# Key and value loads of an image in fifteen transfers by strips, spread over 26 steps

**Profiler page.** One profiled execution on the slowest core, in us unless ns is written; L12 is line 12 of the kernel. 1 busy time (PEld: TensorE's weight loads), 2 busy tenths in 40 slices (PEclk: granted clock), 3 DMA queues, 4 the chain that ended last, 5 costly groups with the idle time before them and its releaser, 6 DMA issues.

```text
span 5345.3 us, 207378 instructions
## 1 busy us (share of the span) xinstructions
PE 4539.0 (85%) x68754; PEld 3141.5 (59%) x68754; DVE 3450.0 (65%) x7969; ACT 3255.1 (61%) x6282; POOL 2752.0 (51%) x9656
## 2 busy tenths in 40 slices
PE   2388888988889898888988889898888988889888
PEld 1165565655656565665656656565665656666564
DVE  2266666766667666666766767566666766667675
ACT  1156656666665766656665665656666575666656
POOL 1245555554555645555564555545555464555563
PEclk9589999999999999999999999999999999999999
DMA  1334343333423343343333433343343333334311
GB/s 55 97 96 107 78 109 83 101 88 93 110 72 107 83 106 98 87 113 75 98 86 95 113 79 104 78 105 95 85 120 73 107 80 102 102 78 112 85 36 33
DMA packets 626836, 484.61 MB, mean 91 GB/s; under 512 B 483792, under 2 KB 613968, under 8 KB 615536
## 3 DMA queue, kind: packets, MB, share of 16 engines
q10 hardware_dynamic: 335360, 205.62, 17.3%
q1 hardware_dynamic: 290416, 265.73, 16.9%
HBM read 262.38 MB, written 208.73 MB: 88 GB/s over the span
## 4 chain that ended last, share of the span: by engine, by line
PE 51%; DMA 16%; ACT 9%; DVE 7%; issue 6%; DVEq 4%; ACTq 3%; SPq 2%; POOL 2%; POOLq 0%
PE ps L988 11%; DMA max_d<-tr 11%; PE ps L1002 8%; PE ps L1019 8%; PE ps L881 4%; PE ps L938 4%; DMA xin<-in_x 4%; DVEq L223 3%; ACTq L237 3%; DVE mx L724 3%; ACT hid L813 3%; PE ps L901 2%; ACT pt L832 2%; ACT L199 2%; PE ps L974 2%
## 5 line engine op out<-in xcount | busy, mean ns | idle before, releaser
L724 DVE TENSOR_REDUCE mx<-ps 128x4 f32<-128x1024 f32 x1568 | 1921.1, 1225 | 1482.2 <-PE ps L988 1134.3
L832 ACT ACTIVATE pt<-ps 128x512 f32<-128x512 f32 x3136 | 1692.4, 592 | 758.7 <-PE ps L1002 722.9
L506 POOL COPY vg<-vs 64x64 f32 x6272 | 1528.6, 244 | 786.2 <-POOL kg L490 585.8
L490 POOL CAST kg<-ks 96x128 fp32r x3136 | 855.4, 297 | 1309.7 <-PE ps L1002 986.8
L988 PE MATMUL ps<-kg,qm 96*128 96x256 f32 x6272 | 1312.6, 333 | 243.9 <-DVE mx L724 132.6
L988 PEld LDWEIGHTS ps<-kg,qm 96*128 96x128 f32 x6272 | 924.0, 197 | 881.0 <-issue 756.0
L1002 PE MATMUL ps<-qm,kg 97*128 97x256 f32 x6272 | 1096.7, 297 | 198.0 <-ACT pt L832 141.7
L1002 PEld LDWEIGHTS ps<-qm,kg 97*128 97x128 f32 x6272 | 909.9, 199 | 264.0 <-issue 152.9
L1019 PE MATMUL ps<-pt,vg 128*32 128x64 f32 x50176 | 1064.5, 227 | 0.0
L1019 PEld LDWEIGHTS ps<-pt,vg 128*32 128x32 f32 x50176 | 804.9, 113 | 220.1 <-issue 23.7
L643 DVE CAST kg<-ks 96x128 fp32r x3136 | 637.0, 246 | 97.1 <-issue 93.7
(11 more groups left out here) (109 smaller groups left out, 3864.5 us busy)
## 6 DMA issues: line engine op xcount, KB each, us to landing
qk_d<-stg SPq DMA_DIRECT2D x224, 448.0 KB
qm<-qk_d ACTq DMA_DIRECT2D x1792, 42.0 KB
ks<-qk_d ACTq DMA_DIRECT2D x96, 784.0 KB, 6.3
vs<-v_d ACTq DMA_DIRECT2D x64, 784.0 KB, 7.3
xin<-in_x SPq DMA_DIRECT2D x119, 224.0 KB, 2.9
xi_d<-xi SPq DMA_DIRECT2D x112, 224.0 KB
qk_d<-stg SPq DMA_DIRECT2D x112, 224.0 KB
max_d<-tr SPq DMA_DIRECT2D x1568, 2.0 KB
```

Source lines behind the costliest of these rows:

```text
L490: j = pool.tensor_copy(kg[slot][0:NP3, :, 2 + k, :], ks[place(m)[0]][0:NP3, :, bass.ds(region, 1), :].rearrange("p g o t -> p g (o t)"))
L506: j = pool.tensor_copy(dst.rearrange("p j (e x) -> p j e x", e=2)[:, :, :, 0:HD], vs[place(m)[0]][rows, bass.ds(region, 1), :].rearrange(" ...
L724: v.tensor_reduce(mx[h % 2][:].rearrange("p (g j e) -> p g j e", g=2, j=2)[:, :, :, 0], ps[:, 0:2, :].rearrange("p g (j k) -> p g j k", j= ...
L832: act.activation(pt[m % 2][:, c], ps[:, 2 + c, :], ACT.Exp, scale=float(HD) ** -0.5).then_inc(S["pt_ready"], 1)
```

**Starting point.**

| | us |
|---|---|
| median of 3 runs | 5325.53 |
| lowest and highest | 5316.54, 5348.36 |
| profiled execution, its own time | 5347.15 |
| its span | 5345.3 |
| busy: TensorE, VectorE, ScalarE, GpSimd | 4539.0, 3450.0, 3255.1, 2752.0 |

**Reference program.**

```python
x = conv(quantize(x), sign(W) * mean(abs(W))) + b
n = layernorm(x)
q, k, v = split(n @ wqkv + bqkv)
qr, kr, vr = to_regions(q), to_regions(k), to_regions(v)      # (B, 49, 64, 64)
idx = top_k(qr.mean(2) @ kr.mean(2).T, 4)                     # per region
kg, vg = kr[idx], vr[idx]                                     # 256 keys, values per region
attn = softmax(scores(qh, kh) * scale)                        # 8 heads of 8 channels
x = x + (attn @ vh) @ wo + bo
x = x + gelu(layernorm(x) @ w1 + bm1) @ w2 + bm2
```

**Change tried.** The five transfers of an image (three of keys for the three slots of a channel, two of values for the two halves) are each cut along the strips into three: strips 0 to 2, 3 and 4, and 5 and 6. The fifteen pieces start at offsets 0, 1, 3, 5, 7, 8, 10, 12, 14, 16, 17, 19, 21, 23 and 25 from step 68 and from step 2, instead of at 0, 2, 4, 6 and 8 from step 70 and from step 6. Image 1's last pieces fall into the next pass of the loop over steps. The routing's lists are stored at the same steps as before, 68 and 4.

```diff
@@ -49,9 +49,13 @@
 F_AT, F_EVERY = 60, 7
 X_AT, X_EVERY = 62, 5
 ROUTE_AT = 62
-A_LOAD, B_LOAD = 70, 6
+ROUTE_A, ROUTE_B = 68, 4
+A_LOAD, B_LOAD = 68, 2
 QK_DMAS, V_DMAS = 3, 4
-KV_DMAS = 5
+KV_CUTS = ((0, 3), (3, 5), (5, 7))
+KV_PARTS = [(n, cut) for cut in KV_CUTS for n in range(5)]
+KV_DMAS = len(KV_PARTS)
+KV_AT = [25 * i // (KV_DMAS - 1) for i in range(KV_DMAS)]
 
 
 def p_item(h):
@@ -236,14 +240,15 @@
             for g, h in heads:
                 eng.dma_start(qm[c % 2][24 * h:24 * h + 24, :, g, h, :].bitcast(F32), src[g, h]).then_inc(q_loaded[c % 2], 16)
 
-        def keys_values(eng, q, i, n):
-
+        def keys_values(eng, q, i, part):
+
+            n, (s0, s1) = part
             if n < 3:
-                src = qk_d[bass.ds(q, 1), i, C:2 * C, n // 2, :].rearrange("o (g c) n -> (o c) g n", g=NG)
-                dst = ks[i][n:NP3:3].rearrange("p g r t -> p g (r t)").bitcast(F32)
+                src = qk_d[bass.ds(q, 1), i, C:2 * C, n // 2, ST * s0:ST * s1].rearrange("o (g c) n -> (o c) g n", g=NG)
+                dst = ks[i][n:NP3:3, :, NW * s0:NW * s1].rearrange("p g r t -> p g (r t)").bitcast(F32)
             else:
-                src = v_d[bass.ds(q, 1), i].rearrange("o t r n -> (o t) (r n)")
-                dst = vs[i][64 * (n - 3):64 * (n - 3) + 64].rearrange("p r n -> p (r n)")
+                src = v_d[bass.ds(q, 1), i, :, NW * s0:NW * s1].rearrange("o t r n -> (o t) (r n)")
+                dst = vs[i][64 * (n - 3):64 * (n - 3) + 64, NW * s0:NW * s1].rearrange("p r n -> p (r n)")
             eng.dma_start(dst, src).then_inc(kv_loaded[i], 16)
 
         def loads(eng, p, h, kind):
@@ -259,21 +264,23 @@
                 if h == A_LOAD:
                     staged_all(eng, p + 1)
                     gathered(eng, p, R)
-                if 0 <= h - A_LOAD < 2 * KV_DMAS and (h - A_LOAD) % 2 == 0:
-                    keys_values(eng, p + 1, 0, (h - A_LOAD) // 2)
+                if h - A_LOAD in KV_AT:
+                    keys_values(eng, p + 1, 0, KV_PARTS[KV_AT.index(h - A_LOAD)])
             local = h if kind == "lead" else h - STEPS
+            if local == B_LOAD and kind == "loop":
+                gathered(eng, p, STEPS)
             if local >= 0 and kind != "last":
-                if local == B_LOAD and kind != "lead":
-                    gathered(eng, p, STEPS)
-                if 0 <= local - B_LOAD < 2 * KV_DMAS and (local - B_LOAD) % 2 == 0:
-                    keys_values(eng, p if kind == "lead" else p + 1, 1, (local - B_LOAD) // 2)
+                if local - B_LOAD in KV_AT:
+                    keys_values(eng, p if kind == "lead" else p + 1, 1, KV_PARTS[KV_AT.index(local - B_LOAD)])
+            elif h < R and h - B_LOAD in KV_AT:
+                keys_values(eng, p, 1, KV_PARTS[KV_AT.index(h - B_LOAD)])
 
         def first_loads(eng):
 
             staged_all(eng, 0)
             queries(eng, 0, 0, [(g, h) for g in range(NG) for h in range(HG)])
-            for n in range(KV_DMAS):
-                keys_values(eng, 0, 0, n)
+            for part in KV_PARTS:
+                keys_values(eng, 0, 0, part)
 
         def staged_all(eng, q):
 
@@ -370,7 +377,7 @@
                     sp.dma_start(max_d[h % RING].rearrange("j (b n) -> b j n", n=32), tr[h % 2][0:128:8, :]).then_inc(hopped[h % 2], 16)
                 if kind == "loop":
                     stage(p + 1, h)
-                    if h == A_LOAD - 2:
+                    if h == ROUTE_A:
                         gathered(sp, p, R)
                         route(p + 1, 0)
                     for k, off in x_item(h):
@@ -379,7 +386,7 @@
                 local = h if kind == "lead" else h - STEPS
                 if local >= 0 and kind != "last":
                     q = p if kind == "lead" else p + 1
-                    if local == B_LOAD - 2:
+                    if local == ROUTE_B:
                         if kind != "lead":
                             gathered(sp, p, STEPS)
                         route(q, 1)
```

**Forecast.** The prediction took a DMA round trip, not an engine, to hold the kernel where the change acts. 190 us gained from smaller pieces less 45 us of added issues made 145 us off 5325.5: 5180 us, between 5060 and 5320.

**Effect.** New time over old: 0.9826, so faster.

| | us |
|---|---|
| before, median of 4 runs | 5326.55 (5316.54 to 5348.36) |
| after, median of 4 runs | 5236.16 (5225.98 to 5246.99) |
| ratio, 95% interval | 0.9826 (0.9804 to 0.9849) |
| profiled execution after: its span | 5227.6 |

What follows compares the result with a forecast made beforehand.

Steps and rivals of the forecast that it cites:

- A wait of 2.0 us goes with each transfer: VectorE's wait for the copy of the row maxima, 347.3 us in 170 waits: about one per large transfer, 160 transfers.
- 250 us are lost in the load stretches: TensorE's matmul starts, loads against quiet stretch: about 8 us lost per load stretch, 16 us a pair, 250 in all.
- The other reckoning of the forecast: TensorE's busy share alone, 0.89 quiet against 0.81 and 0.76 with loads: 7 us a pair, 110 us.
- Three quarters come back: Smaller pieces, landing in 2 to 3 us, delay copies by less than two steps' slack: 190 of 250 us gained.
- A quarter of the added issues is on the path, 45 us: ScalarE's queue: 320 more issues of 602 ns, 190 us if nothing hid them, a quarter on the path costs 45 us.
- The loads of x: nothing: ScalarE idles 266.2 us for loads of x, which meet smaller but more pieces: no gain or loss counted.
- The case for a slower kernel: Thirty pieces disturb as before, every issue delays an exponential: some 90 us lost, 5415 us; slower by over 1%, chance 0.12.

**Why the prediction was right in direction, and too large.**

The kernel went from 5326.55 to 5236.16 us, ratio 0.9826 (0.9804 to 0.9849). The forecast was 5180 us, 145 us less than before instead of 90; its range, 5060 to 5320, holds the time.

**The main cause.** A large key or value transfer makes the small copy of the row maxima, which goes through DRAM every step, late for the reduction two steps on. In each kernel the time of 852 copies can be read off SyncE's queue. Of these 118 took over 3.5 us before and 98 over 4.5; after it 5 and none, against about 1.7 us undisturbed. Loading 1/49 of the bytes at the old steps took 170 us off the kernel (5337.87 to 5167.81), so that is what the bytes of the transfers cost; with the fifteen pieces of the changed schedule cut to 16 KB each (3/49 of the bytes) the ratio is 0.9696, so 69 us of it are still paid. Neither half of the change brings its gain alone: three pieces back to back at the old steps gained 0.7%, whole transfers over the new steps lost 1.6%.

**How a late copy costs time.** It does so twice. TensorE stands idle, and then, as the profiles show, it runs part of the next work at the lower of its two clock levels. In steps 2 to 15 of a pair, the worst place before, its mean granted clock was 0.886 (1.00 is all of the stretch at 2.4 GHz, 0.50 all at 1.2 GHz), after the change 0.974, and 0.982 with few bytes (the mean of the two kernels just named, in which each transfer or piece is 16 KB). Over the whole kernel TensorE was busy 4539.0 us before and 4468.6 us after with the same 68754 matmuls: 70 of the 118 us between the two profiled executions. In the step of the kernel with whole transfers over the new steps that took 4.98 us where 2.1 are usual, TensorE was busy throughout at a granted clock of 0.50, after it had been idle 2.01 of the 6.46 us before. Without the bytes, TensorE's waits for the maxima and the row they make fell by 92.8 us and all its idle time by 93.8, so by these sums the idle part is that of the copy; no run delayed or sped up the copy alone.

**"A wait of 2.0 us goes with each transfer": right in size.** VectorE's wait for the copy was 347.3 us before and is 117.8 after; 56.1 are left when the loads move next to nothing. The difference is 291.2 us in 120 waits (170 against 50), 1.8 us for each of 160 transfers.

**"250 us are lost in the load stretches": the term that was mis-sized.** It measured 170 us. The forecast took TensorE's rate of starting matmuls from a quiet stretch and used it for two stretches with another mix of work, each put at a loss of 8 us. Against the same steps of the two kernels with few bytes, steps 70 to 77 lost 3.5 us and steps 6 to 13 lost 7.0. The whole pair lost 11.8 us (319.3 against 307.5), not 16: 9.1 in steps 2 to 15, 4.1 in steps 68 to 79, 0.8 in steps 80 to 94, and 2.1 us came back in steps 16 to 29. The other reckoning of the forecast, by the share of busy time, comes to 7.8 us a pair and 125 us (it says 7 and 110), and was rightly held to be too low: busy time at the lower clock is a loss too, about 6.6 of the 11.8 us.

**"Three quarters come back": too high.** Of the cost of the bytes, 0.9826 against a floor of 0.9696 gives 1.74 of 3.04 points, 57%. The reason given was that a piece lands in 2 to 3 us, by the rate of a whole transfer, and so delays a copy by less than two steps of 3.3 us. But a landing doesn't shrink in proportion to the bytes: 16 KB landed after 2.0 to 2.5 us (median), and with every transfer cut in two along the strips, 336 and 448 KB, after 3.8 to 4.9. And steps are 2.1 to 6 us long, and the new places include short ones: steps 26 to 28 cost 1.2 us more a pair than with few bytes, step 86 0.9 us.

**"A quarter of the added issues is on the path, 45 us": no such cost was found.** With few bytes, fifteen issues an image at the new steps against five at the old ones made 8.5 us, with overlapping intervals (0.9657 to 0.9736 against 0.9643 to 0.971). The issues of keys did take 604 ns each; those of values took 489, not the 602 that the sum used for all.

Put together, three quarters of the missing 80 us made the forecast 60 us too good and the share of 57% another 31, and the issues at 8.5 us instead of 45 gave 36 back: that is the distance from 145 to 90. The direction was right by its mechanism; that the time lies well inside the range is helped by two errors that partly cancel.

**"The loads of x: nothing".** ScalarE's wait for x fell from 266.2 to 180.8 us; with few bytes at the new steps it is 171.0. How much of that reached the end of the kernel no run separates.

**The case for a slower kernel**, thirty pieces that disturb as much as ten transfers and every issue on the path, was wrong in both parts for these pieces. Its first part comes near the truth for others: with every transfer in two halves, at ten spread steps, the gain was gone (0.9995 for halves by strips, 1.0048 by partitions), and with whole transfers spread over the same 26 steps the kernel stood at 1.0159.

**What stays open.** Why a piece by strips delays a copy less. Every transfer cut in two along the strips (rows of 5.4 and 7.2 KB) and every transfer cut in two by channels or tokens, so by partitions (rows of 12.5 KB), differ by half a point, 0.9995 against 1.0048. At the fifteen steps of the change the two ways of cutting differ by 3.5 points, 0.9826 by strips and 1.0173 by 1/2, 1/4 and 1/4 of the partitions, with pieces of 336 and 224 KB against 392 and 196. There a copy behind a key piece of only 196 KB, 8 channels in rows of 12.5 KB, took 3.80 us, and behind 224 KB by strips 2.66. So bytes alone don't decide; whether the rows do or the few channels isn't settled. The Trainium skill (DMA: Bandwidth & Descriptors, "Queues, rings and completion order") says that a DMA engine takes turns between the queues by packets. If a packet grows with the row, a copy would be held up less by short rows; the halves show half a point of that at most.

**What to carry to other kernels.**

Where a small transfer is part of every step's loop, size the large ones so that the small one, delayed by them, still lands within the shortest steps near it, and only then spread them: spreading alone puts each large transfer where it meets a fresh, tighter step. Before a split is judged by its added issues, run the schedule once with almost no bytes; that one kernel separates what the bytes cost from what the issues cost. Measure a stretch against the same steps of a kernel without the load, not against another stretch with other work. And where TensorE waits, look at its granted clock in the steps behind the wait: here about half of the loss was longer busy time at the lower level, which no list of waits shows.

**What the runs showed of the hardware.**

- A 2 KB copy from SBUF to DRAM took about 1.7 us from its issue to the next issue on its queue, which waited for it, 4.65 us when it was issued 1.3 us after a 784 KB load on the other queue, and up to 7.95 us in the kernel before. The eight longest there were all issued at step 11 of a pair, where eight query loads stand around a key load; with few bytes in the loads, at the same steps and with the same query loads, 5 of 852 copies took over 3.5 us, the longest 6.5.
- The landing of a load was not in proportion to its bytes: keys of 784 KB took 6.3 us (median), of 448 KB 4.5, of 336 KB 3.8, of 16 KB 2.5.
- TensorE's granted clock fell behind late copies: 0.886 in steps 2 to 15 before, 0.974 after. With whole transfers at the new steps it was 0.997 in steps 2 to 15, where they cost nothing, and 0.876 in steps 16 to 29, where they did. Busy time multiplied by granted clock stayed at 267 us a pair before, after and with few bytes.
- Issues on ScalarE's queue at 604 ns (keys) and 489 ns (values) apiece, 320 more of them, one at a time: 8.5 us in all, not told from zero. Three in a row held ScalarE for 1.99 us ahead of its next work.
- The sum of waits on one line did not track the time: at 117.1 us of VectorE's waits the kernel stood at 0.9934, at 117.8 us at 0.9826; and at 258.6 us it was slower than at 347.3 us.
